# A graph network's first edge layer as two 64-row matmuls in bank pairs, and one PSUM bank for its second

### What is the reference?

```python
def _L2_gnn_ref(x, edge_index, edge_attr, W1, b1, W2, b2, We1, be1, We2, be2,
                res_w, dot_scale, ln_g, ln_b):
    # N, D, ED, L = 12500 nodes, 64, 32, 5 layers; 212500 edges
    for l in range(W1.shape[0]):
        h = _leaky(x @ W1[l] + b1[l]) @ W2[l] + b2[l]
        e = _leaky(edge_attr @ We1[l] + be1[l]) @ We2[l] + be2[l]
        msg = h[src] * e * dot_scale[l]
        agg = jax.ops.segment_sum(msg, dst, num_segments=n)
        out = x + agg * res_w[l]
        mu = jnp.mean(out, axis=-1, keepdims=True)
        var = jnp.mean(jnp.square(out - mu), axis=-1, keepdims=True)
        x = (out - mu) * jax.lax.rsqrt(var + LN_EPS) * ln_g[l] + ln_b[l]
    return x

x = _layernorm(x + _L0_gnn_ref(...))   # attention
x = _layernorm(x + _L1_gnn_ref(...))   # three graph convolutions
x = _layernorm(x + _L2_gnn_ref(...))   # the function above; the change acts here
x = _layernorm(x + _L3_gnn_ref(...))   # mean aggregation
```

### Which lines change?

PSUM has eight banks. In a hybrid pass, the two matmuls of the first edge layer now take only the 64 rows of the array that hold non-zero weights (rows 0 to 63 for the first, 64 to 127 for the second), and each writes the first half of a bank of its own: banks 3 and 4 for even units, 5 and 6 for odd ones. ScalarE reads both banks of a pair with one instruction of the same 512 columns. The strip sums move to bank 7. The second edge layer keeps one bank (2) where it had two (2 and 3), so TensorE waits, before the second edge layer of unit w, for the product of unit w-1 where it had waited for that of unit w-2. The number of matmuls, their columns and the data are the same.

```diff
--- before.py
+++ after.py
@@ -1080,13 +1080,16 @@
                         attr=2 + f % 2, loads=i * (per // 2) + (f // 2 + 1), chunk=None, **common)
 
         def hybrid_pass(block):
-            expanded, far_bank, strip_bank = bank[0], bank[1], bank[6]
+            expanded, far_bank, strip_bank = bank[0], bank[1], bank[7]
 
             def edge_bank(w):
-                return bank[2 + w.side]
-
-            def hidden_bank(w):
-                return bank[4 + w.side]
+                return bank[2]
+
+            def hidden_bank(w, pair):
+                return bank[(3, 5)[w.side] if pair == 0 else (4, 6)[w.side]][:, 0:2 * P]
+
+            def hidden_banks(w):
+                return banks[:, 3:5, 0:2 * P] if w.side == 0 else banks[:, 5:7, 0:2 * P]
 
             w1, b1 = COLS["l2"](params, "We1"), COLS["l2"](params, "be1")
             w2 = COLS["l2"](params, "We2")
@@ -1173,7 +1176,7 @@
                 def copy_hidden(w):
                     act.wait_ge(s_hid, w.n + 1)
                     act.wait_ge(s_edge, w.n + 1)
-                    act.activation(hidden[:, w.side, :], hidden_bank(w), ACT.Identity, bias=b1).then_inc(s_act_hid, 1)
+                    act.activation(hidden[:, w.side, :].rearrange("p (n e) -> p n e", n=2), hidden_banks(w), ACT.Identity, bias=b1).then_inc(s_act_hid, 1)
 
                 def high_part(w):
                     act.wait_ge(s_mult, w.n + 1)
@@ -1216,14 +1219,15 @@
                     if not early:
                         pe.wait_ge(s_act_hid, w.n - 1)
                     for pair in range(2):
-                        ins = pe.matmul(hidden_bank(w)[:, pair * 2 * P:(pair + 1) * 2 * P], w1[:, pair * P:(pair + 1) * P],
-                                        attr_buf[:, w.attr, :, :].rearrange("p a e -> p (a e)"), start=True, stop=True)
+                        half = slice(pair * (P // 2), (pair + 1) * (P // 2))
+                        ins = pe.matmul(hidden_bank(w, pair), w1[half, pair * P:(pair + 1) * P],
+                                        attr_buf[half, w.attr, :, :].rearrange("p a e -> p (a e)"), start=True, stop=True)
                     ins.then_inc(s_hid, 1)
 
                 def edge_features(w, early=False):
                     pe.wait_ge(s_leaky, w.n + 1)
                     if not early:
-                        pe.wait_ge(s_mult, w.n - 1)
+                        pe.wait_ge(s_mult, w.n)
                     pe.matmul(edge_bank(w), ones_bf, bias_parts.unsqueeze(1).broadcast_to([P, G, D]), start=True, stop=False)
                     for half in range(2):
                         for pair in range(2):
@@ -1271,7 +1275,7 @@
                     if w_ahead:
                         hidden_layer(w_ahead, early and w_ahead.n < 2)
                     if w_later:
-                        edge_features(w_later, early)
+                        edge_features(w_later, early and w_later.n < 1)
                     if w:
                         add_up(w)
```

### What does the profiler show before the change?

The page is one execution under the profiler, slowest core; times in us unless marked ns, Lnnn a source line. Parts: engine busy times, 40 slices in busy tenths (PEclk is TensorE's granted clock), DMA queues, the critical chain, the costliest instruction groups (busy, mean ns, idle before and its releaser), DMA issues. The chain is left out here.

```text
span 22015.3 us, 385263 instructions
## 1 busy us (share of the span) xinstructions
PE 13672.2 (62%) x123910; PEld 11592.2 (53%) x124067; DVE 9805.3 (45%) x18585; ACT 5854.7 (27%) x11169; POOL 9805.1 (45%) x10022
## 2 busy tenths in 40 slices
PE   0344444556556666666777677767767776777465
PEld 0222223556445556565666566656656665666464
DVE  8444444436851211213444554454554445444313
ACT  0000000111643333333333333333333333332233
POOL 0455554662844344342444444444444444444342
PEclk9566665555677777777888788888878887888677
DMA  2211111111654444343333233323323322332343
GB/s 78 43 38 38 39 38 38 51 50 46 227 176 112 110 108 113 105 112 93 84 80 80 59 83 81 79 67 82 83 62 80 80 77 60 81 79 76 84 112 88
DMA packets 1281223, 1800.52 MB, mean 82 GB/s; under 512 B 558054, under 2 KB 817510, under 8 KB 1279974
## 3 DMA queue, kind: packets, MB, share of 16 engines
q1 hardware_dynamic: 978113, 1423.30, 21.9%
q0 software_dynamic: 296960, 327.11, 8.1%
q10 hardware_dynamic: 5040, 35.13, 0.4%
HBM read 1475.83 MB, written 308.76 MB: 81 GB/s over the span
## 5 line engine op out<-in xcount | busy, mean ns | idle before, releaser
L1163 POOL DMA_INDIRECT rows_buf<-feature_table,idx_buf x4320 | 4380.1, 1014 | 5066.4 <-DMA idx_buf<-src_idx 3381.0
L886 POOL DMA_INDIRECT rows_buf<-feature_parts,idx_buf x2176 | 2058.9, 946 | 2991.4 <-PE banks L941 2021.2
L928 PE MATMUL banks<-sums_space,tmp 128*128 128x192 bf16 x13720 | 2140.6, 282 | 1653.4 <-issue 1163.5
L1243 PE MATMUL banks<-table_parts,tmp 128*128 128x64 bf16 x36750 | 1662.5, 202 | 1495.7 <-issue 1375.0
L898 ACT ACTIVATE sums_space<-banks 128x384 bf16<-128x384 f32 x3920 | 1643.4, 452 | 3418.5 <-PE banks L915 2154.0
L928 PEld LDWEIGHTS banks<-sums_space,tmp 128*128 128x128 fp8e4 x13720 | 1495.1, 139 | 1889.2 <-issue 1863.5
L1243 PEld LDWEIGHTS banks<-table_parts,tmp 128*128 128x128 fp8e4 x36750 | 1422.9, 103 | 1692.7 <-issue 1686.7
L915 PE MATMUL banks<-table_parts,tmp 128*128 128x192 bf16 x13720 | 2114.5, 279 | 304.2 <-DMA tmp<-one_hots 280.4
L735 POOL DMA_INDIRECT rows_buf<-attention_table,idx_buf x1664 | 1574.8, 946 | 1525.9 <-DVE parts L1465 974.1
L1219 PE MATMUL banks<-attr_buf,params 128*128 128x256 f32 x5660 | 1982.8, 472 | 355.5 <-issue 197.8
L1314 DVE TENSOR_TENSOR onehot<-banks,early 128x448 f32<-128x448 f32 x875 | 545.4, 623 | 3597.3 <-ACT early L1191 1373.4
(11 more groups left out here) (395 smaller groups left out, 21672.6 us busy)
## 6 DMA issues: line engine op xcount, KB each, us to landing
tmp<-one_hots SPq DMA_DIRECT2D x1855, 448.0 KB
attr_buf<-cell_attr SPq DMA_DIRECT2D x875, 128.0 KB
one_hots<-tmp SPq DMA_DIRECT2D x245, 448.0 KB
attr_buf<-attr SPq DMA_DIRECT2D x653, 128.0 KB
rows_buf<-feature_table,idx_buf POOLq DMA_INDIRECT x4320
gathered_rows<-rows_buf SPq DMA_DIRECT2D x208, 272.0 KB
rows_buf<-gathered_rows SPq DMA_DIRECT2D x208, 272.0 KB
rows_buf<-feature_parts,idx_buf POOLq DMA_INDIRECT x2176
```

Source lines behind the costliest of these rows:

```text
L886: pool.indirect_dma_start(out=far_rows[:, u, t, :], out_offset=None, in_=table3, in_offset=bass.IndirectOffsetOnAxis(ap=idx_buf[:, u, t:t ...
L928: ins = pe.matmul(bank[4 + h][:, half * 3 * D:(half + 1) * 3 * D], dst_cells[:, k, :, j, half], cell_rows[:, q, j % 2 * 3 * D:(j % 2 + 1) ...
L1163: pool.indirect_dma_start(out=edge_rows[:, u, t, :], out_offset=None, in_=table, in_offset=bass.IndirectOffsetOnAxis(ap=idx_buf[:, u, t:t ...
L1243: ins = pe.matmul(expanded[:, j * D:(j + 1) * D], src_cells[:, w.k, j, side * P:(side + 1) * P], table_parts[:, 2 * (w.k * CELLS + j) + si ...
```

### How long did it take before?

| what | value |
|---|---|
| time, median of 3 runs | 21987.89 us (21932.34 to 22009.5) |
| the profiled execution: time, span | 22017.05 us, 22015.3 us |
| TensorE matmul / weight load busy | 13672.2 us (62%) / 11592.2 us (53%) |
| VectorE, ScalarE, GpSimd busy | 9805.3 us (45%), 5854.7 us (27%), 9805.1 us (45%) |
| mean granted TensorE clock | 0.75 |
| one ms inside a hybrid pass (12900 to 13900 us): TensorE, VectorE, ScalarE, GpSimd busy | 760.49, 487.82, 317.46, 453.45 us at granted clock 0.85 |

### Faster or slower?

The kernel now needs 1.6% more time.

The changed kernel takes 22324.07 us (median of 8 runs, 22305.62 to 22358.93) against 21985.32 us for the kernel before in the same session: a ratio of 1.0158, 95% interval 1.0146 to 1.0171. It is slower by about 340 us. The profiled execution has a span of 22322.6 us and a mean granted clock of 0.732, against 0.75 before.

The account below looks back on a forecast made before the run. The prediction took TensorE to bound the hybrid passes over 1415 turns. A 340 us gain from the tiles less 240 us of new waiting made 100 us less, 21890 us, with a range of 21480 to 22320 us.

Parts of the forecast that it names:

- TensorE sets the pace in the hybrid passes: Hybrid passes: TensorE is the busiest engine, its idle time mostly put down to issue, 1375.0 us ahead of the expansion alone.
- A wait of 0.1 to 0.25 us on a mean turn, 240 us in all: Before the second edge layer: one bank makes TensorE wait for the previous unit's product, costing 140 to 350 us, taken as 240.
- much of the new wait would fall into time that TensorE idled anyway: Second edge layer: much of the long waits falls where TensorE crawled anyway, VectorE's backlog hides more; short waits cost nearly fully.
- A gain of 340 us from the tiles: First edge layer: one slot of four goes, 0.19 x 1.26 x 1415 = about 340 us; 680 us if wholly side by side.
- one of four instruction slots of 0.19 us: First edge layer, dense turn: only the first pair's second and second pair's first instruction overlap, saving one of four 0.19 us slots.
- the mean slowness of these matmuls before the change (1.26): First edge layer: mean busy time of 1.40 us a turn against 1.11 us in a dense turn, so the saving is scaled by 1.26.
- The strongest way to the other side, 22290 us by waits that aren't covered: Second edge layer: uncovered long waits lose about 0.45 us a turn (640 us) against 340 gained; slower by over 0.3% given 0.36.

### Why was the prediction wrong?

The prediction was 21890 us, slightly faster than before; the kernel takes 22324.07 us, a ratio of 1.0158.

**The main cause of the measured loss is the wait that comes with one bank for the second edge layer.** Put alone into the kernel before, with full-row matmuls and both banks kept, "wait for the product of unit w-1 in place of w-2" takes the kernel from 21487.76 to 21903.68 us, a ratio of 1.0183 (1.0149 to 1.0217), in a later session. The changed kernel with its matmuls put back to full rows takes 21907.5 us there, within 4 us of that. With the second bank and the old wait given back (and the sums left unread, to free a bank), the tiled kernel is at 1.003 and its full-row control at 0.9984.

**TensorE sets the pace in the hybrid passes: right.** Both a wait put before it and work taken from it moved the time.

**A wait of 0.1 to 0.25 us on a mean turn, 240 us in all: right mechanism, but half of its price was left out.** The prediction found second edge layers that had begun before the product they would now wait for, and reckoned that much of the new wait would fall into time that TensorE idled anyway. That held. Beside the full-row control, TensorE's idle time ahead of the second edge layer rose by 470 us with the wait alone, but its idle time in the passes as a whole by only 217 us, and by 252 us with full rows beside one bank: near the 240 us. What failed is the step that priced the wait by idle time only. Measured alone, the wait costs 416 us, 0.29 us on each of the 1415 turns, because the clock of the passes is 0.82 with it and 0.85 in the control, and the same matmuls kept TensorE busy for 203 to 242 us longer. One stretch of the changed kernel shows how: in 4.5 us in which TensorE, held by the product, worked 0.09 us, the granted clock fell from 1.00 to 0.50, and the next 3.5 us ran at 1.2 GHz.

**A gain of 340 us from the tiles: this step failed too, and by the same missing term, the clock.**

- The gain in a dense turn came out near the forecast by luck. The prediction expected one of four instruction slots of 0.19 us to be saved, since two instructions of a pair need the same rows. In fact the pairs run wholly side by side, which by itself would save the 0.43 us that leaving one of the two matmuls out saves (from the start of the first edge layer to the next matmul it is 0.95 us with both on full rows, 0.52 us with one). But the change of form to 64 rows and back costs about 0.10 us ahead of the first edge layer and 0.11 us behind it: with both matmuls on the same 64 rows, so that they can't overlap, the stretch from the expansion's start to the bias matmul took 2.38 us against 2.17 us. The tiles side by side take 1.95 us for it. The Trainium skill, "TensorEngine Tiling (Array Packing)", section Tiling Modes, says that different tiles can load weights and multiply in parallel, and that changing the tiling mode drains TensorE; the trace agrees with the first by the four weight loads in 0.30 us against 0.73 us, and with the second by the 0.10 and 0.11 us.
- The saved time was then scaled by the mean slowness of these matmuls before the change (1.26) and multiplied by the number of turns, as if the clock stayed where it was. It didn't. An estimate from the dense turn is 0.21 x 1415 = about 300 us saved at full clock. With the second bank and the old wait given back, the tiles instead ended 114 us behind their full-row control: the first edge layer had 474 us less busy time, but the mean granted clock of the hybrid passes was 0.80 against 0.85, the three largest of the other matmul groups took 363 us longer for unchanged work, and TensorE was busy for 193 us more in all. In the changed kernel the clock is 0.78, against 0.83 before it in the same session, and the expansion's matmuls alone took 129 us longer than before the change.

That the clock falls when the first edge layer gives the array less to do, tiled or not, is shown by two more runs. With one full-row matmul instead of two, 0.43 us of a dense turn are gone, about 610 us over 1415 turns; the clock was 0.81 against 0.85 and the kernel gained only 0.8% (0.9902 against 0.9984), some 175 us. With both matmuls on the same 64 rows the clock was 0.81 as well, and the kernel was 2.3% slower than with full rows (1.0213 against 0.9984, some 490 us), of which the 0.21 us a turn explain about 300 us. The 42 matmuls of an expansion take 1.39 us in a dense turn of each of these kernels, so what slows the unchanged work is how much of it falls into stretches at the lower clock. The Trainium skill, "TensorE: Matmul & The Clock Gate", Part 1, says that the throttled clock is the default state and activity releases it; the runs with an added wait (0.85 to 0.82) and with a matmul left out (0.85 to 0.81) agree in direction.

**The strongest way to the other side, 22290 us by waits that aren't covered:** the time came within 40 us of it by luck, through another split: 0.29 us a turn of wait instead of 0.45, half of it clock, and a gain near zero instead of 340 us.

Three things stay open. What the tiles do beside one bank is known only across two sessions (1.0158 with them, 1.0189 with full rows): about 0.3% of saving at the medians, with overlapping intervals. What in the array's work the clock answers to isn't shown: with both matmuls on the same 64 rows TensorE was busy for a larger share of the passes (7854.27 of 10171.21 us) than with full rows (7138.12 of 9686.48 us), and the clock was lower all the same. And the products that come late, such as one that began 6.06 us after VectorE's last work on a "remote" release, were taken as they are: what delays them, and TensorE's long idle times put down to issue, wasn't tried.

### What carries over to other kernels?

A bank taken from a double buffer is paid for on the engine that sets the pace. Look in the timeline for each time at which the producer now starts before the consumer of the other bank has ended. Part of those lengths is covered by idle time that was there anyway (about half, here), but TensorE's clock can fall through the wait, and here that cost as much again as the idle time that was left. Time saved inside TensorE may not be counted as saved where its granted clock is below 1 either: less array work can lower the clock for all the rest. So compare the granted clock and the mean time of untouched matmuls first.

### What did the runs show of the hardware that was not expected?

- Two 64-row float32 matmuls of two instructions each run wholly side by side in different banks: 0.64 us to the next matmul, against 0.95 us with full rows and 0.52 us for one alone. Their four weight loads take 0.30 us together.
- Going from full rows to 64 rows costs about 0.10 us, and going back about 0.11 us, at full clock. The next full-row weight load no longer runs ahead of its matmul (both start at 14030.60).
- Halving TensorE's work on the first edge layer, by tiles or by leaving one matmul out, lowered the mean granted clock of the passes from 0.85 to 0.80 or 0.81; the same work on 64 rows in sequence did so too (0.81), though TensorE was then busy longer (7854.27 us of 10171.21 us against 7138.12 us of 9686.48 us).
- A wait ahead of one group of matmuls slowed the others: with the wait alone the clock was 0.82 against 0.85, and the same 73587 matmuls kept TensorE busy for 242 us longer.
- One ScalarE instruction that reads 256 columns in each of two banks takes as long as one of 512 columns in one bank: a median of 670 ns in the changed kernel, and 671 ns before.
